# A state-space stage on one core: TensorE's list of rows, convolution and sums written in another order

## What was changed

TensorE: the convolution's two halves are apart (half 0 two chunks ahead at step 15, half 1 at step 0 of the next chunk); row 0 of the next chunk is spread at step 12 ahead of the extra groups; the gate moves from step 2 to 3, behind the first sum and ahead of row 3; the projection comes ahead of the output; the step size comes ahead of row 4 at step 6; the sums of steps 12 and 13 move into the next chunk's step 0. ScalarE: silu from step 3 to 4, the rows' copy from 5 to 6. GpSimd's pairs are 2 and 7 in place of 3 and 7 (in the third chunk of four still 7 alone). VectorE: `positive`, a part of the step size, comes ahead of the product of step 10.

```diff
-POOL_PAIRS = ((3, 7), (3, 7), (7,), (3, 7))
+POOL_PAIRS = ((2, 7), (2, 7), (7,), (2, 7))
...
-        CONV_PE, Z_PE, D_PE, OUT_PE, XPROJ_PE, DT_PE, EP_PE, EQ_PE = 0, 2, 3, 4, 4, 6, 12, 12
-        SPREAD_PE = {**{2 * kk - 2: kk for kk in range(1, NPAIR)}, 14: NPAIR}
-        XC_ACT, DBC_ACT, EXP_ACT, ONE_ACT, LN_ACT = 3, 5, 7, 9, 11
+        DT_PE, EP_PE, EQ_PE, CONV_PE = 6, 12, 12, 15
+        SPREAD_PE = {6: 4, 8: 5, 10: 6}
+        XC_ACT, DBC_ACT, EXP_ACT, ONE_ACT, LN_ACT = 4, 6, 7, 9, 11
...
-        TOTAL = [[], [(1, NS - 2), (1, NS - 1)], [], [(0, 0), (0, 1)], [], [(0, 2), (0, 3)]] + [
-            [(0, t - 2)] for t in range(6, NS)]
+        TOTAL = {5: (2, 3), **{t: (t - 2,) for t in range(6, 13)}, 14: (11,)}
...
                     g = CH * i + ch
-                    kk = SPREAD_PE.get(s, -1)
-                    if 0 <= kk < NPAIR:
-                        spread(i, ch, kk)
-                    if after and s == CONV_PE:
-                        for m in range(NM):
-                            conv(i, ch + 1, m)
-                    if after and s == Z_PE:
-                        gate(i, ch + 1)
-                    if s == D_PE:
+                    if s == 0:
+                        if before:
+                            total(g - 1, 12)
+                        spread(i, ch, 1)
+                        if before:
+                            total(g - 1, 13)
+                        if after:
+                            conv(i, ch + 1, 1)
+                    elif s == 1:
+                        if before:
+                            total(g - 1, 14)
+                        spread(i, ch, 2)
+                        if before:
+                            total(g - 1, 15)
+                    elif s == 3:
                         skip_term(g, ch % 2)
+                        total(g, 0)
+                        if after:
+                            gate(i, ch + 1)
+                        spread(i, ch, 3)
+                    elif s == 4:
+                        if after:
+                            xproj(i, ch + 1)
+                        total(g, 1)
+                        if before:
+                            out(g - 1, i, ch - 1)
+                    if after and s == DT_PE:
+                        step_size(i, ch + 1)
+                    if s in SPREAD_PE:
+                        spread(i, ch, SPREAD_PE[s])
+                    if after and s == EP_PE:
+                        spread(i, ch + 1, 0)
                     if s == EP_PE:
                         extra_P(i, ch, first, last)
                     if s == EQ_PE:
                         extra_Q(i, ch, first, last)
-                    for back, t in TOTAL[s]:
-                        if before or not back:
-                            total(g - back, t)
-                    if kk >= NPAIR and after:
-                        if kk == NPAIR:
-                            pe.wait_ge(P_free, p_no("xproj", i, ch + 1) + 1)
-                        spread(i, ch + 1, kk - NPAIR)
-                    if before and s == OUT_PE:
-                        out(g - 1, i, ch - 1)
-                    if after and s == XPROJ_PE:
-                        xproj(i, ch + 1)
-                    if after and s == DT_PE:
-                        step_size(i, ch + 1)
+                    for t in TOTAL.get(s, ()):
+                        total(g, t)
+                    if s == CONV_PE and not (last and ch >= CH - 2):
+                        conv(i, ch + 2, 0)
...
                     scans(n, s, i, ch, i % PAIRS * CH + ch)
+                    if after and s == REL_DVE:
+                        positive(g + 1)
                     if s % 2 == 0 and s < NS - 2 and s // 2 + 1 not in POOL_PAIRS[ch % KT]:
                         drive(s // 2 + 1, i, ch, g)
...
-                    if after and s == REL_DVE:
-                        positive(g + 1)
```

More of the change, by code:

```diff
@@ L637, in _ @@
             spread(0, 0, 0)
+            conv(0, 1, 0)
             bodies(pe, body)
-            for s in range(2):
-                total(NG - 1, NS - 2 + s)
+            for s in range(12, NS):
+                total(NG - 1, s)
             LAST = BODIES - 1
```

## The computation

```python
xz = jnp.einsum('bld,ed->ble', x, in_proj_w)
xi, z = jnp.split(xz, 2, axis=-1)
xc = silu(causal_conv4(xi) + conv_b)
dbc = jnp.einsum('bld,ed->ble', xc, x_proj_w)           # dt (8), B (16), C (16)
dt = softplus(dt @ dt_proj_w.T + dt_proj_b)
dA = jnp.exp(dt_t[:, :, None] * A)
h = dA * h + (dt_t * x_t)[:, :, None] * B_t[:, None, :]  # along the positions
y = jnp.einsum('bds,bs->bd', h, C_t)
y = (y + xc * D_param) * silu(z)
out = jnp.einsum('bld,od->blo', y, out_proj_w)
```

## Where the time went without the edit

| | |
|---|---|
| time before, median of 3 | 11094.35 us (11092.95 to 11097.48) |
| profiled execution | 11096.79 us, span 11095.0 us |
| VectorE busy | 9307.1 us (84%) |
| TensorE busy | 9091.6 us (82%) |
| GpSimd busy | 7879.2 us (71%) |
| ScalarE busy | 6206.5 us (56%) |
| granted TensorE clock, mean | 0.907 |
| scans (L850) | 3200 on `dbx`, 896 on `dbp`, 1261 and 1265 ns each |
| products (L829) | 800, 2267 ns each |
| from 4000 to 6000 us (32 chunks): busy VectorE, GpSimd, TensorE, ScalarE | 1802.59, 1748.30, 1617.06, 1283.92 us |

### Its profile

How to read it: one execution, slowest core, us unless ns; L and a number is a source line. 1 busy time by engine, 2 the same in 40 slices (tenths; PEclk the granted TensorE clock), 3 DMA queues, 4 the chain that set the end, 5 groups by cost and what they waited for, 6 DMA issues and landing times. The chain is left out here.

```text
span 11095.0 us, 120103 instructions
## 1 busy us (share of the span) xinstructions
PE 9091.6 (82%) x28388; PEld 3665.2 (33%) x28388; DVE 9307.1 (84%) x8366; ACT 6206.5 (56%) x8875; POOL 7879.2 (71%) x4310
## 2 busy tenths in 40 slices
PE   3788788787878888888888887888868999999997
PEld 1222222222222222222222222222225655655654
DVE  5899998999999898989899898999965777777775
ACT  2666666666666666666666666666643333333332
POOL 2888888888888888888888888888862333333332
PEclk8889898898988888888898898988889999999998
DMA  5333333333333333333333333333331011011010
GB/s 165 75 92 88 85 90 85 93 90 89 87 85 96 83 92 86 86 94 87 93 84 86 93 84 89 87 85 95 84 91 26 25 29 29 25 29 29 25 29 20
DMA packets 495717, 826.77 MB, mean 75 GB/s; under 512 B 72568, under 2 KB 210976, under 8 KB 492704
## 3 DMA queue, kind: packets, MB, share of 16 engines
q1 hardware_dynamic: 494880, 817.61, 28.6%
HBM read 470.26 MB, written 75.50 MB: 49 GB/s over the span
## 5 line engine op out<-in xcount | busy, mean ns | idle before, releaser
L994 POOL TENSOR_TENSOR hc<-h,cq 128x1024 f32<-128x1024 f32 x2048 | 4808.9, 2362 | 880.2 <-DVE h L850 858.8
L850 DVE TENSOR_TENSOR_SCAN h<-dA,state,dbx 128x512 f32<-128x512 f32 x3200 | 3857.6, 1261 | 193.1 <-ACT dA L734 151.2
L734 ACT ACTIVATE dA<-dt,A 128x512 f32<-128x512 f32 x4096 | 2750.0, 682 | 1839.8 <-DVE h L850 1788.7
L593 PE MATMUL yp<-hc,both 128*64 128x512 f32 x8192 | 2320.7, 671 | 732.1 <-POOL hc L994 732.0
L829 DVE TENSOR_TENSOR dbx<-u,bB 128x2048 f32<-128x2048 f32 x800 | 1813.4, 2267 | 527.8 <-PE bB L583 514.3
L593 PEld LDWEIGHTS yp<-hc,both 128*64 128x64 f32 x8192 | 480.4, 144 | 2386.7 <-POOL hc L994 1327.4
L583 PE MATMUL bB<-dbc,sel 128*128 128x512 f32 x1600 | 1039.3, 736 | 279.3 <-DVE dbx L829 232.5
L850 DVE TENSOR_TENSOR_SCAN h<-dA,state,dbp 128x512 f32<-128x512 f32 x896 | 1096.4, 1265 | 56.6 <-POOL dbp L984 41.5
L984 POOL TENSOR_TENSOR dbp<-u,bq 128x1024 f32<-128x1024 f32 x448 | 1058.0, 2362 | 26.7 <-DMA bq<-cd 17.1
L1945 POOL TENSOR_TENSOR a_X<-a_X,a_qn 128x512 f32<-128x512 f32 x128 | 208.0, 1656 | 881.5 <-PE a_bc L1319 758.6
L1955 POOL TENSOR_TENSOR a_half<-a_l 128x256 f32<-128x256 f32 x256 | 188.4, 736 | 861.0 <-DVE a_l L1816 861.0
(11 more groups left out here) (246 smaller groups left out, 14072.0 us busy)
## 6 DMA issues: line engine op xcount, KB each, us to landing
cq<-cd SPq DMA_DIRECT2D x1024, 256.0 KB, 3.9
dt<-dt SPq DMA_DIRECT2D x1024, 128.0 KB, 2.3
u<-u SPq DMA_DIRECT2D x1024, 128.0 KB, 2.3
bq<-cd SPq DMA_DIRECT2D x448, 128.0 KB, 3.8
xs<-in_x_dram SPq DMA_DIRECT2D x16, 2048.0 KB, 7.9
xn<-in_x_dram SPq DMA_DIRECT2D x32, 1024.0 KB, 5.5
xr<-in_x_dram SPq DMA_DIRECT2D x32, 1024.0 KB, 6.6
x<-xr SPq DMA_DIRECT2D x32, 1024.0 KB, 5.6
```

The lines of the kernel that those rows point to most:

```text
L593: ins = mm(yp[m * HALF:(m + 1) * HALF, s % 2, :], k["both"][:, :], hc[s % HR][:, m, :], start=False, stop=(s >= NS - 2))
L734: A(dA[dA_bank(s, m)][:, :], dt2[q][:, s % 2, m, :], ACT.Exp, scale=k["A"][:, s % 2 * NM + m, s // 2:s // 2 + 1]).then_inc(dA_ready, 1)
L850: nc.vector.tensor_tensor_scan(h[s % HR][:, m, :], dA[dA_bank(s, m)][:, :], src[:, f, m, :], start, ALU.mult, ALU.add).then_inc(scan_done, 1)
L994: tt(hc[s % HR][:, :, :], h[s % HR][:, :, :], cq[part % 2][:, kk % CPAIRS, :].unsqueeze(1).broadcast_to([P, NM, T]), ALU.mult).then_inc(hc ...
```

## Forecast, written ahead of the run

VectorE was taken to set the pace of the state-space stage, 128 chunks of about 62.5 us. Waits removed (5.3 us a chunk) less new ones (4.9) gave 55 us saved: 11040 us, between 10870 and 11190.

## Timing with the edit

Run time stayed within half a per cent, up by 0.49%.

The changed kernel takes 11150.25 us (median of 5, 11142.93 to 11154.64) against 11096.39 us before on the same chips: a ratio of 1.0049, 95% interval 1.0034 to 1.0063. It is slower by 54 us, and 55 us faster was forecast. The time lies inside the range, on the other side of "no change".

A forecast was written before the change was run, and what follows sets the result against it.

The forecast's parts named there:

- the boundary wait: Chunk boundary: VectorE's wait for the next chunk's row of B, about 3 us a chunk, goes with that row issued at step 12.
- the one at step 2: Step 2: VectorE's wait for a row of B, most of the rest of 4.0 us a chunk, was expected to go.
- the decay wait: Step 3: VectorE's wait for a decay, 1.3 us a chunk, was expected to go.
- the wait of step 4: From step 4: later silu delays step 5's decay and row 3; about 2.9 us, 1.5 more one chunk in four: 3.3.
- the wait of step 6: Step 6: row 4 comes about 15 us after step 3 ends, VectorE wants it at 13.4: about 1.6 us.
- the sum, 0.4 us a chunk to the good: State-space stage: 5.3 us a chunk taken out less 4.9 put in, 0.4 to 0.5 gained, 55 us in 128 chunks.
- the strongest way to the other side: Steps 4 and 6: each new wait a microsecond longer, TensorE's list at the lower clock after waiting for silu; 11230 us.
- a chance of 0.55 for faster: Whole kernel: chances of 0.55 for faster, 0.13 for the same and 0.32 for slower.
- GpSimd's pair 2: GpSimd: pair 2 comes two steps sooner, but its products are done before step 5's scans, so it should cost nothing.

## Review

### Why the prediction was right in its waits and wrong in its sum

**The main cause.** The changed kernel is 54 us slower because the waits it makes (5.7 us a chunk, ahead of the products of rows 1, 3 and 4 and the scans of step 5) are larger than those it takes out (5.2 us). It holds a gain and a loss of nearly the same size. With the part around the chunk boundary alone the kernel took 10670 us against 11098 (-428 us); with the part at steps 3 to 6 alone it took 11468 us (+370 us). They would add to -58 us, and together they measured +54, mainly because either part ends some of the same waits, at step 2 and ahead of the scans of step 15, and because row 1 at step 0 waits longer with both in. Steps 3 to 6 cost that much because ScalarE's trip from the decays to silu and back, some 7 us from the first table load to the end of the next decay, was moved to a place where VectorE has less work that does not need a decay, and because TensorE's list puts row 4 of B behind the step size.

**Right: the boundary wait.** The forecast said that row 0 of the next chunk, spread at step 12 ahead of the layer-norm and projection groups, ends VectorE's wait at the end of a chunk. It fell from 2.88 to 0.42 us a chunk, the one at step 2 from 1.03 to nothing, and the decay wait, which the forecast put at step 3 and the trace shows ahead of the scans of step 4, from 1.10 to nothing. What the forecast left out is the 0.4 that stays: with the row there early, the transfers of `u` end last (47.9 us from 500 to 8100 us, none before).

**Right: the wait of step 4, and what makes it.** The forecast was 2.9 us at steps 4 and 5, since ScalarE's trip to silu and back makes both row 3 of B and the decay of step 5 late, and 1.5 more in one chunk of four. The gaps there are 3.12 us a chunk ahead of the product of row 3 and 0.37 ahead of the scans of step 5 (1.54 in the third chunk of four). ScalarE's rows of the changed kernel show the trip:

```profile
4523.10 1.28 ACT L700 ACT_TABLE_LOAD   x1
4524.40 0.69 ACT L700 ACTIVATE xc<-bP,cb 128x512 f32<-128x512 f32 x1
4524.98 0.68 ACT L701 ACTIVATE xc<-bQ,cb 128x512 f32<-128x512 f32 x1
4527.16 0.60 ACT L740 ACTIVATE zs<-bP 128x512 f32<-128x512 f32 x1 [1.50 <-PE bQ L495]
4527.65 0.59 ACT L741 ACTIVATE zs<-bQ 128x512 f32<-128x512 f32 x1
4528.26 1.28 ACT L747 ACT_TABLE_LOAD   x1
4529.56 0.69 ACT L747 ACTIVATE dA<-dt,A 128x512 f32<-128x512 f32 x1
```

From the table load at 4523.10 to the decay's end at 4530.25 it takes 7.15 us, of which 1.50 are a wait for the gate's matmuls, which themselves wait for silu. VectorE has 2.43 us of scans and a product of 2.29 to do meanwhile. The trace names row 3 of B as what ends the wait, and with row 3 spread ahead of the gate the kernel was not faster but 92 us slower than the changed one: VectorE then waited 3.1 us for the decay. The row and the decay are late for one reason, and moving one of them gains nothing.

Where the trip starts, and what product lies beside it, sets the price. With GpSimd's pairs back at 3 and 7 and silu left at step 4 the kernel took 11350 us (200 more than the changed one, a decay wait of 5.29 us). With silu and the gate back at steps 3 and 2 and the pairs left at 2 and 7 it took 10952 (199 less). With both back, and TensorE's order of steps 3 to 6 with row 4 ahead of the step size, it took 10670.

The Trainium skill, page "ScalarE: Activation LUTs", section "What ACT_TABLE_LOAD costs", gives about 1283 ns for the load and about 1380 ns of drain for every switch to another set of functions. The load agrees with the 1.28 us here. The drain does not show: the operation ahead ends at 4528.24, the load starts at 4528.26 and the decay at 4529.56. The measurement decides, and a switch is 1.3 us here.

**Right: the wait of step 6.** 1.6 us were forecast for row 4 of B, which stands behind a long list of TensorE's, and 1.38 measured (1.52 in three chunks of four, 0.93 in the third). Its cause held too: with row 4 put ahead of the step size and nothing else changed, the kernel took 10953 us, 197 fewer than the changed one. TensorE's list between the gate and row 4:

```profile
4525.14 1.12 PE L495 MATMUL bP<-xn,w_z 128*128 128x512 f32 x2 [1.71 <-ACT xc L700]
4526.10 1.02 PE L495 MATMUL bQ<-xn,w_z 128*128 128x512 f32 x2
4526.96 1.02 PE L582 MATMUL bB<-dbc,sel 128*128 128x512 f32 x2
4527.82 1.98 PE L495 MATMUL bP<-xc,w_xp 128*128 128x512 f32 x4
4529.72 1.08 PE L592 MATMUL yp<-hc,both 128*64 128x512 f32 x4
4530.73 1.98 PE L495 MATMUL bQ<-yg,w_out 128*128 128x512 f32 x4
4532.65 1.94 PE L592 MATMUL yp<-hc,both 128*64 128x512 f32 x8
4534.51 1.13 PE L495 MATMUL bP<-dbc,w_dt 128*128 128x512 f32 x2
4535.48 1.02 PE L495 MATMUL bQ<-dbc,w_dt 128*128 128x512 f32 x2
4536.33 1.02 PE L582 MATMUL bB<-dbc,sel 128*128 128x512 f32 x2
```

From the gate's end (4527.12) to the row's end (4537.35) it is 10.2 us without a gap worth the name; 10.5 were forecast. The Trainium skill, page "TensorE: Matmul & The Clock Gate", section "Step-by-step: what each phase is for", says that matmuls stay in program order and only weight loads are pulled ahead; by that rule row 3, ready to go, stands behind a gate that waits for silu, and the trace agrees: its matmul starts at 4526.96, behind both halves of the gate.

**Wrong: the sum, 0.4 us a chunk to the good, measured 0.34 to the bad** (62.95 to 63.29 us a chunk). The forecast summed three waits taken out and two made, and put the wait for row 1 at step 0 at nothing. Three terms were mis-sized or missing; each measured size is the gap in the changed kernel against the same gap before:

- The gain was set at 5.3 us a chunk for the boundary, step 2 and the decay of step 4. It is 2.46 (product of row 0) + 1.11 (step 2) + 1.26 (scans of step 4) = 4.8, since the boundary keeps 0.4 for `u`. Step 15's scans gave 0.40 that nobody had counted.
- The price at steps 4 to 6 was set at 4.9 us and is 3.14 (product of row 3) + 0.54 (scans of step 5) + 1.46 (product of row 4) = 5.1. The excess goes with TensorE's clock. In 74 of 96 chunks the product of row 3 waited 2.92 us, in 5 it waited 3.04, and in 17 it waited 3.04 to 4.74 with the granted clock below full in the 5 us before; the mean is 3.12. In one chunk of the changed kernel the granted clock was 0.57 from 4779 to 4783 us, after a stretch in which TensorE had waited 2.9 us for `yg` and 1.8 for silu; the gate took 1.65 + 1.91 us in place of 1.12 + 1.02, and the product waited 4.74 us for row 3 in place of 2.92:

```profile
4778.68 1.65 PE L495 MATMUL bP<-xn,w_z 128*128 128x512 f32 x2 [1.83 <-ACT xc L700]
...
4780.13 1.91 PE L495 MATMUL bQ<-xn,w_z 128*128 128x512 f32 x2
...
4783.26 2.29 DVE L842 TENSOR_TENSOR dbx<-u,bB 128x2048 f32<-128x2048 f32 x1 [4.74 <-PE bB L582]
```

- A wait at step 0 for row 1 of B was not in the sum: 0.56 us a chunk, the largest of the three, and most of it in the last chunk of four (1.75 there, 0.32 in the third). TensorE's list around it, in a chunk whose step 12 holds two projections:

```profile
4686.82 5.46 PE L495 MATMUL bP<-y,w_proj 128*128 128x512 f32 x8 [1.42 <-ACT y L689]
...
4695.64 1.94 PE L592 MATMUL yp<-hc,both 128*64 128x512 f32 x8
4697.51 3.70 PE L495 MATMUL bP<-xn,w_tap 128*128 128x512 f32 x8
4701.14 1.08 PE L592 MATMUL yp<-hc,both 128*64 128x512 f32 x4
4702.15 1.12 PE L582 MATMUL bB<-dbc,sel 128*128 128x512 f32 x2
```

The half convolution at step 15 stands ahead of row 1 and starts late, as the second projection ends at 4695.7; VectorE wanted the row at 4701.7 and went on at 4703.31. The change moved row 0 out of that crowd and left row 1 in it.

TensorE's clock belongs to this wait. From 4684 to 4690 us the granted clock was 0.50 (1.2 GHz), and the first projection took 5.46 us. With the boundary part alone the list is the same here, and in 7 of 24 such chunks the first projection ran at the full clock, and VectorE did not wait for row 1. In this one the granted clock was 1.00 from 4425 to 4430 us:

```profile
4425.94 3.69 PE L495 MATMUL bP<-y,w_proj 128*128 128x512 f32 x8 [1.41 <-ACT y L690]
```

In the other 17 it took 5.4 to 6.7 us, and the wait was 0.3 to 1.8 us. In the changed kernel it took 5.1 to 6.7 us in all 24, and the wait was 1.3 to 2.6 us. The place in the list counts too: with steps 3 to 6 alone, where row 1 comes ahead of the whole convolution, the projection took 5.1 to 6.8 us and VectorE did not wait for row 1. No kernel was run with the convolution half alone elsewhere, so how much it has of this, beside the sums moved with it, is not shown.

The first term is 0.5 short and 0.4 of it came back at step 15, the second adds 0.2 and the third 0.6: 0.5 - 0.4 + 0.2 + 0.6 = 0.9, less 0.16 at the scans of step 6, about the 0.8 us between forecast and outcome. The forecast had named TensorE's lower clock as the strongest way to the other side, but as a microsecond more at each of steps 4 and 6. There it added about 0.2 us at step 4 and nothing at step 6 (1.52 or 0.93 us in every chunk); it came in where no price stood, at step 0. With a gain and a price of some 5 us each, a sum of 0.4 was smaller than the error of its terms, and a chance of 0.55 for faster, on a range of 320 us, said so only in part.

**Right: GpSimd's pair 2 costs nothing by its earlier product.** VectorE's waits for `dbp`, the product that GpSimd makes, were 38.7 us from 500 to 8100 us before and are gone after it.

### What to carry to other kernels

When a change has several parts, price each at its own step and run them apart: here the net of +54 us hid a part worth -428 us. A detour of one engine (a change of function table with a wait inside it) costs its length less the work the waiting engine can do beside it, so place it where that work is longest, and where two things are late for one reason, moving the one that the trace names only renames the wait. In an engine that works in order, put the short operation that the pacing engine needs next ahead of whatever waits for a third engine or is long.

### What the runs showed of the hardware that was not expected

Slower variants tend to have TensorE at its lower clock for more of the time, but not in strict order. Between 500 and 8000 us the share of time at the lower level (1.2 GHz), summed from the clock records of the traces, was 20% with the boundary part alone (10670 us), 22% with silu and the gate put back (10952), 20% with row 4 ahead of the step size (10953), 22% before (11096), 23% after (11150), 25% with row 3 ahead of the gate (11242), 27% with the pairs put back (11350) and 24% with steps 3 to 6 alone (11468). Which came first is not settled by this. Within a chunk the effect on a wait is seen: at the lower clock the gate's matmuls took 3.6 us in place of 2.1, and VectorE's wait behind them grew from 2.92 to 4.74 us. A first projection at the lower clock took 5.1 us or more in place of 3.7, and in the last chunk of four VectorE waited for row 1 of B only then.
